# Two graph layers on one core: joint one-hot comparisons, one signal per pair in the sort, and no range checks

**Trace summary.** One profiled execution on the slowest core, in us unless ns is written; L12 is line 12 of the kernel. 1 busy time (PEld: TensorE's weight loads), 2 busy tenths in 40 slices (PEclk: granted clock), 3 DMA queues, 4 the chain that ended last, 5 costly groups with the idle time before them and its releaser, 6 DMA issues.

```text
span 2987.7 us, 42134 instructions
## 1 busy us (share of the span) xinstructions
PE 1988.3 (67%) x10220; PEld 1747.8 (59%) x10220; DVE 1644.8 (55%) x5782; ACT 893.0 (30%) x2543; POOL 2127.5 (71%) x2168
## 2 busy tenths in 40 slices
PE   2677778885333333322998558888787688888775
PEld 1355556554333333312887358888787488887774
DVE  9988887775322222247555245544544754455455
ACT  0044445554000000001110334444443444444441
POOL 3777677777777777778777777777775377777771
PEclk9999999999555555555555766666766666667775
DMA  2000000001323222330000144444444344444442
GB/s 85 2 4 5 5 5 5 5 5 40 104 76 79 79 76 77 80 31 1 2 2 2 45 124 128 129 132 128 128 130 97 94 129 128 131 129 128 129 118 30
DMA packets 127587, 211.06 MB, mean 71 GB/s; under 512 B 59466, under 2 KB 70412, under 8 KB 126988
## 3 DMA queue, kind: packets, MB, share of 16 engines
q0 software_dynamic: 82944, 146.87, 19.0%
q1 hardware_dynamic: 44428, 61.51, 7.7%
HBM read 193.75 MB, written 14.47 MB: 70 GB/s over the span
## 4 chain that ended last, share of the span: by engine, by line
POOL 48%; issue 18%; DVE 14%; PE 10%; DMA 5%; ACT 4%; POOLq 0%; ACTq 0%; DVEq 0%; SPq 0%
POOL arena L1157 14%; POOL kv L801 12%; POOL grouped_d L598 11%; POOL kv L1157 11%; PE PS L534 4%; DVE arena L386 4%; DMA arena<-kv_d,S 3%; PE PS L507 2%; DMA kv<-kv_d,S 2%; PE PS L489 2%; ACT arena L556 1%; PE PS L530 1%; ACT arena L562 1%; ACT arena L561 1%; DVE arena L383 1%
## 5 line engine op out<-in xcount | busy, mean ns | idle before, releaser
L1157 POOL DMA_INDIRECT arena<-kv_d,S x528 | 518.4, 982 | 160.8 <-issue 155.0
L598 POOL DMA_INDIRECT grouped_d<-pay,rows x416 | 430.9, 1036 | 170.0 <-issue 131.5
L1259 PE MATMUL PS<-work,R 128*128 128x128 f32 x1760 | 538.3, 403 | 15.5 <-DVE work L1194 14.9
L801 POOL DMA_INDIRECT kv<-kv_d,S x440 | 425.9, 968 | 140.4 <-issue 130.7
L1249 PE MATMUL PS<-arena,work 128*128 x1760 | 385.3, 387 | 208.8 <-DVE work L1177 181.3
L589 POOL DMA_INDIRECT sorted_d<-S,rows x416 | 402.7, 968 | 149.9 <-issue 132.1
L1157 POOL DMA_INDIRECT kv<-kv_d,S x352 | 342.7, 974 | 175.3 <-issue 105.4
L1249 PEld LDWEIGHTS PS<-arena,work 128*128 128x128 f32 x1760 | 334.2, 283 | 220.4 <-issue 219.5
L881 PE MATMUL PS<-R,work 128*128 x880 | 216.0, 427 | 339.8 <-DVE work L843 338.5
L881 PEld LDWEIGHTS PS<-R,work 128*128 128x128 f32 x880 | 195.8, 327 | 360.2 <-issue 360.2
L1259 PEld LDWEIGHTS PS<-work,R 128*128 128x128 f32 x1760 | 390.6, 273 | 22.9 <-issue 22.6
(11 more groups left out here) (253 smaller groups left out, 2959.6 us busy)
## 6 DMA issues: line engine op xcount, KB each, us to landing
work<-segT_d SPq DMA_DIRECT2D x165, 256.0 KB, 3.5
kv<-kv_d,S POOLq DMA_INDIRECT x792, 2.6
arena<-kv_d,S POOLq DMA_INDIRECT x528, 2.9
grouped_d<-pay,rows POOLq DMA_INDIRECT x416
sorted_d<-S,rows POOLq DMA_INDIRECT x416
kv_d<-arena SPq DMA_DIRECT2D x12, 512.0 KB, 2.9
sorted_d<-S SPq DMA_DIRECT2D x1, 2200.0 KB, 7.8
S<-sorted_d SPq DMA_DIRECT2D x1, 2200.0 KB, 8.8
```

The lines of the kernel that those rows point to most:

```text
L598: gp.indirect_dma_start(out=grouped_d, out_offset=bass.IndirectOffsetOnAxis(ap=rows1[0:n, t:t + 1], axis=0), in_=pay1[0:n, t, :], in_offse ...
L801: gp.indirect_dma_start(out=kv[:, g % SLOTS, j, 0:2 * D0], out_offset=None, in_=kv0_d, in_offset=bass.IndirectOffsetOnAxis(ap=S0[:, t, 1:2 ...
L1157: gp.indirect_dma_start(out=ring[s][:, j, :], out_offset=None, in_=kv1_d[l], in_offset=bass.IndirectOffsetOnAxis(ap=S1[:, t, 1:2], axis=0) ...
L1259: nc.tensor.matmul(PS[:, ds(blocks[g % 3][j] * DM, DM)], R[:, s, j, :], vw[:, n % 3, j, :], start=False, stop=True, skip_group_check=True)
```

**Starting point.**

| what | value |
| --- | --- |
| time, median of 3 (lowest to highest) | 2987.62 us (2984.12 to 2990.12) |
| the profiled execution: its time, its span | 2989.49 us, 2987.7 us |
| TensorE matmul busy | 1988.3 us (67%) |
| VectorE busy | 1644.8 us (55%) |
| ScalarE busy | 893.0 us (30%) |
| GpSimd busy | 2127.5 us (71%) |
| chain that ended last, largest shares | GpSimd 48%, issue 18%, VectorE 14%, TensorE 10% |

**Reference program.**

```python
edge_index = jnp.stack([src, dst])
h = jnp.maximum(_layernorm(x, axis=-1), 0.0)
x = x + _L0_gnn_ref(h, edge_index, edge_attr_8, ...)   # groups edges by dst
h = jnp.maximum(_layernorm(x, axis=-1), 0.0)
x = x + _L1_gnn_ref(h, edge_index, ...)                # groups edges by src, two layers
# L0: 8 heads of 8
logits = jnp.sum(q[dst_e] * k[src_e], axis=-1) * scale + attn_bias
attn = _segment_softmax(logits, dst_e, E)              # with the maximum of each node
out = segment_sum(v[src_e] * attn[..., None], dst_e, E).reshape(E, EMBED) @ Wo + bo
# L1, each of two layers: 4 heads of 32
att = jnp.exp(jnp.clip(jnp.einsum('ehd,ehd->eh', q[rows], k[cols]), -10.0, 10.0))
att = att / (segment_sum(att, rows, nvar)[rows] + 1e-08)
embeds = _layer_norm(segment_sum((att[..., None] * v[cols]).reshape(-1, D_MODEL), rows, nvar) + embeds, ...)
```

**Change tried.** The low-digit one-hots of a group become one comparison of 128 x 512 elements with a broadcast low digit, which is now float16. In the second pass of the first sort the semaphores of ranks, of first places and of diagonals count pairs of columns instead of columns, and ranks have none of their own. The edge-wise one-hots R of pass B become one comparison a group; those of pass C move from ScalarE (five operations a group) to VectorE (one). The run-time range checks of the register loads of block numbers go.

```diff
-            for j in range(EG):
-                done = nc.vector.tensor_scalar(B16[:, b, j, :], iota16[:, :], klo[:, g * EG + j:g * EG + j + 1],
-                                               None, ALU.is_equal)
-            done.then_inc(s_oh, 1)
+            nc.vector.tensor_tensor(B16[:, b, :, :], iota_l, klo[:, cols].unsqueeze(2).to_broadcast([P, EG, P]),
+                                    ALU.is_equal).then_inc(s_oh, 1)
...
-                    since(dve, s_first, c - 1)
-                    dve.wait_ge(s_bc, u + 1)
+                    if k == 0:
+                        since(dve, s_first, u - 1)
+                        dve.wait_ge(s_bc, u + 1)
                     nc.vector.scalar_tensor_tensor(
...
-                        accum_out=rank[:, s, j:j + 1]).then_inc(s_rank, 1)
-                    dve.wait_ge(s_look, u + 1)
-                    nc.vector.scalar_tensor_tensor(
...
+                        accum_out=rank[:, s, j:j + 1])
+                    if k == 0:
+                        dve.wait_ge(s_look, u + 1)
+                    done = nc.vector.scalar_tensor_tensor(
...
+                    if k == 1:
+                        done.then_inc(s_first, 1)
...
-                    pe.wait_ge(s_diag, 2 * u + 2)
-                    since(pe, s_rank, 2 * u - 2)
+                    pe.wait_ge(s_diag, u + 1)
+                    since(pe, s_first, u - 1)
...
         def load_tensor(table, g, most):
             _, got = nc.values_load_multi_w_load_instructions(
-                table[:, g * TG:(g + 1) * TG], min_val=0, max_val=most, engines=[mybir.EngineType.PE])
+                table[:, g * TG:(g + 1) * TG], min_val=0, max_val=most, engines=[mybir.EngineType.PE],
+                skip_runtime_bounds_check_because=CLAMPED)
...
-                for j in range(TG):
-                    t = g * TG + j
-                    done = nc.vector.tensor_scalar(R[:, g % SLOTS, j, :], iota[:, :], seg0[:, t:t + 1], None,
-                                                   ALU.is_equal)
-                done.then_inc(s_R0, 1)
+                nc.vector.tensor_tensor(R[:, g % SLOTS, :, :], iota_t4,
+                                        seg0[:, g * TG:(g + 1) * TG].unsqueeze(2).to_broadcast([P, TG, P]),
+                                        ALU.is_equal).then_inc(s_R0, 1)
...
+            def one_hot(g):
+                n = l * NG + g
+                since(dve, s_sum1, n - SLOTS + 1)
+                nc.vector.tensor_tensor(R[:, n % SLOTS, :, :], iota_t4,
+                                        seg1[:, g * TG:(g + 1) * TG].unsqueeze(2).to_broadcast([P, TG, P]),
+                                        ALU.is_equal).then_inc(s_R1, 1)
+
             one_hot_t(0)
             for g in range(NG):
                 if g + 1 < NG:
                     one_hot_t(g + 1)
                 logits(g)
+                one_hot(g)
                 if g > 0:
                     weigh(g - 1)
...
         def c_scalar(act, l):
-            def one_hot(g):
...
-                for j in range(TG):
-                    t = g * TG + j
-                    done = nc.scalar.activation(R[:, s, j, :], iota[:, :], ACT.Abs, scale=-1.0,
-                                                bias=seg1[:, t:t + 1])
-                done.then_inc(s_dist1, 1)
-                act.wait_ge(s_dist1, n + 1)
-                nc.scalar.activation(R[:, s, :, :], R[:, s, :, :], ACT.Relu, scale=-1.0,
-                                     bias=ones[:, 0:1]).then_inc(s_R1, 1)
```

More of the change, by code:

```diff
@@ L32 @@
 FAR = -1000
+CLAMPED = "the vector engine clamps the block numbers to the last block"
 EARLY, BESIDE, BETWEEN = 104, 0, 8
@@ L119, in build @@
         digit_i = take(EC, dt=i32)
-        khi = take(EC, dt=f16)
-        klo, keyc = take(EC), take(EC)
+        khi, klo = take(EC, dt=f16), take(EC, dt=f16)
+        keyc = take(EC)
         A16 = take(2, EG, HI, dt=f16)
@@ L128, in build @@
         Hs = take(2, P)[0:HI]
-        scr, scr2 = take(2, 2 * P), take(2, P)
+        scr, scr2 = take(2, 2, 2 * P), take(2, 2, P)
         rank, first = take(QUAD, EG), take(QUAD, EG)
@@ L239, in build @@
         s_bc = sem("s_bc")
-        s_rank = sem("s_rank")
         s_look = sem("s_look")
@@ L311, in build @@
         s_clear = sem("s_clear")
-        s_dist1 = sem("s_dist1")
         s_R1 = sem("s_R1")
@@ L379, in build @@
         iota_h = iota16[:, 0:HI].unsqueeze(1).to_broadcast([P, EG, HI])
+        iota_l = iota16[:, :].unsqueeze(1).to_broadcast([P, EG, P])
         def onehots(g, b):
@@ L429, in sort_vector @@
                     dve.wait_ge(s_h, g * (EG // 2) + 1)
-                    since(dve, s_first, g * EG)
+                    since(dve, s_first, g * (EG // 2))
                     onehots(g + 1, 1 - b)
@@ L434, in sort_vector @@
                     u, k = c // 2, c % 2
-                    since(dve, s_first, c - 1)
-                    dve.wait_ge(s_bc, u + 1)
+                    if k == 0:
+                        since(dve, s_first, u - 1)
+                        dve.wait_ge(s_bc, u + 1)
                     nc.vector.scalar_tensor_tensor(
-                        scr[:, k, 0:(k + 1) * P], KEYS[u % 2][:, 0:(k + 1) * P], keyc[:, c:c + 1],
+                        scr[:, u % 2, k, 0:(k + 1) * P], KEYS[u % 2][:, 0:(k + 1) * P], keyc[:, c:c + 1],
                         ones_below[:, (1 - k) * P:2 * P], ALU.is_equal, ALU.mult,
-                        accum_out=rank[:, s, j:j + 1]).then_inc(s_rank, 1)
-                    dve.wait_ge(s_look, u + 1)
-                    nc.vector.scalar_tensor_tensor(
-                        scr2[:, k, :], LOOK[u % 2][:, k * P:(k + 1) * P], 1.0, B16[:, b, j, :], ALU.mult, ALU.mult,
-                        accum_out=first[:, s, j:j + 1]).then_inc(s_first, 1)
+                        accum_out=rank[:, s, j:j + 1])
+                    if k == 0:
+                        dve.wait_ge(s_look, u + 1)
+                    done = nc.vector.scalar_tensor_tensor(
+                        scr2[:, u % 2, k, :], LOOK[u % 2][:, k * P:(k + 1) * P], 1.0, B16[:, b, j, :], ALU.mult, ALU.mult,
+                        accum_out=first[:, s, j:j + 1])
+                    if k == 1:
+                        done.then_inc(s_first, 1)
                     if 0 <= c - QUAD * EG < 3 * (2 * NB + 1):
@@ L452, in rows_vector @@
             more = MORE[q % 2]
-            dve.wait_ge(s_first, (q + 1) * QUAD * EG)
+            dve.wait_ge(s_first, (q + 1) * QUAD * EG // 2)
             dve.wait_ge(s_more, q + 1)
@@ L531, in sort_tensor @@
                                      start=True, stop=True).then_inc(s_bc, 1)
-                    since(pe, s_first, 2 * u - 2)
                     for j in range(2):
@@ L553, in sort_scalar, with diagonals @@
             act.wait_ge(s_key, 1)
-            def diagonal(c):
-                nc.scalar.activation(diag[:, c % (2 * EG), :], ident16[:, :], ACT.Copy,
-                                     scale=keyc[:, c:c + 1]).then_inc(s_diag, 1)
+            def diagonals(u):
+                for c in (2 * u, 2 * u + 1):
+                    done = nc.scalar.activation(diag[:, c % (2 * EG), :], ident16[:, :], ACT.Copy,
+                                                scale=keyc[:, c:c + 1])
+                done.then_inc(s_diag, 1)
             def transposed(g, b):
@@ L566, in table @@
                 nc.scalar.copy(Hs[:, slot, :], H).then_inc(s_hs, 1)
-            for c in range(EG):
-                diagonal(c)
+            for u in range(EG // 2):
+                diagonals(u)
             table(1, 0)
@@ L579, in sort_scalar @@
                         since(act, s_bc, u - 1)
-                        diagonal(2 * u + EG)
-                        diagonal(2 * u + EG + 1)
+                        diagonals(u + EG // 2)
                 if g + 1 < NEG:
@@ L888, in a_scalar @@
                 nc.scalar.copy(values[:, g * TG:(g + 1) * TG, :], kv[:, g % SLOTS, :, D0:2 * D0]).then_inc(s_vc, 1)
+        iota_t4 = iota[:, :].unsqueeze(1).to_broadcast([P, TG, P])
         LGT = S0[:, :, 2:W0P].rearrange("p t h -> p h t")
@@ L1209, in c_scalar @@
         def c_scalar(act, l):
-            def one_hot(g):
-                n = l * NG + g
-                s = n % SLOTS
-                since(act, s_sum1, n - SLOTS + 1)
-                for j in range(TG):
-                    t = g * TG + j
-                    done = nc.scalar.activation(R[:, s, j, :], iota[:, :], ACT.Abs, scale=-1.0,
-                                                bias=seg1[:, t:t + 1])
-                done.then_inc(s_dist1, 1)
-                act.wait_ge(s_dist1, n + 1)
-                nc.scalar.activation(R[:, s, :, :], R[:, s, :, :], ACT.Relu, scale=-1.0,
-                                     bias=ones[:, 0:1]).then_inc(s_R1, 1)
-            if l == 0:
-                act.wait_ge(s_seg1, 1)
-            one_hot(0)
             for g in range(NG):
                 n = l * NG + g
-                if g + 1 < NG:
-                    one_hot(g + 1)
```

(4 more changed lines are left out.)

**Effect.** Slower: a run takes 2.5% more time than it did.

The changed kernel takes 3064.15 us (median of 8 runs, 3057.82 to 3065.87) against 2989.70 us for the kernel before in the same comparison: a ratio of 1.0249, 95% interval 1.0238 to 1.026, so 2.5% slower. The profiled execution's span is 3062.6 us, 74.9 us more than before.

The account below looks back on a forecast made before the run. GpSimd's issuing of 2152 indirect DMAs was taken to bound the kernel, so gains come only where it waits or VectorE slows it. 22 + 3 - 1.5, about 23 us, gave 2964 us, range 2945 to 2983.

Parts of the forecast that it names:

- 22 us gained in the sort: First sort: row numbers come early enough that GpSimd sets the pace, taking 22 of the 25 us of its waits.
- 3 us gained beside pass B: Second scatter, beside pass B: fewer small VectorE operations may give GpSimd 3 us.
- 1.5 us lost in the layers: Layers: 0.69 us a group moves to VectorE, absorbed by its gather waits except about 0.7 us at each layer's end.
- That GpSimd's issuing bounds the kernel: Whole kernel: GpSimd issues 2152 indirect DMAs one after the other, and the diff removes none.
- the strongest way to a slower kernel: Layers: each of 220 new one-hots holds one gather 0.65 us, adding 143 us, about 3107 us; slower given 0.06.
- The row that was read as an oddity of the scans: Profile rows cited for the slower case: a scatter beside long scans takes 1.63 us instead of 0.97.
- The float32 product taken as evidence for the length of a joint comparison: VectorE: one comparison over 512 elements should take about 0.69 us, as the float32 product of that size does.
- The joint comparison's own gain for VectorE: Sort: one comparison for four saves VectorE 0.08 us in each of 104 groups, 8 us in each of two passes.
- The joint signals: Sort: they save further VectorE waits, helping row numbers come early; no separate size given.
- off the path, as forecast: Register loads' range checks: they are on TensorE's queue, off the path; no term in the sum.

**Why the forecast of a faster kernel was wrong.**

The main cause, shown: the kernel ends with GpSimd's row of 2152 indirect DMAs, and an indirect DMA that begins while VectorE runs an instruction with two operands in SBUF waits until that instruction ends. The change made such instructions long, 0.69 us each, and put them beside three of GpSimd's four stages: the first sort, the scatters beside pass B (the first graph layer's weighted sums) and the gathers of pass C (the two layers that follow). Beside pass B the scatters went from about 0.98 to 1.41 us. With only the index row that this one-hot compares with moved to PSUM, at the same length and pace, they took 1.02 us and the kernel 3017.86 us instead of 3064.15; with all one-hots as they had been, and the rest of the change kept, it took 2985.83 us against 2987.56 before.

Of the 78.3 us that the joint one-hots cost (3064.15 less 2985.83), pass B's account for 46.3 (index row in PSUM) and pass C's for 28.3 (back on ScalarE, 3035.84 us). The 3.7 us that remain would be the first sort's, which was not run alone; they are no larger than what the comparisons leave uncertain. The profile says much the same: GpSimd was 5.3 us late after the sort and pass A (the first layer's gathers), lost 42.9 us more beside pass B and 26.6 us more in the layers.

The Trainium skill's page "SBUF — State Buffer", section "Who interferes with whom", says that a VectorE instruction with two SBUF inputs contends with a GpSimd instruction that reads SBUF, and it calls the port pair that the two share an exclusive lock. The trace agrees: the wait lasts to the end of the instruction, with 447 ns of delay against 446 ns of one-hot left. The same section of the Trainium skill's page reports a probe in which tensor_tensor did not stall a DMA, and gives as an inferred reason that descriptor generation needs only the write interface. Here tensor_tensor held 104 indirect DMAs for 46.4 us, and the measurement decides; these DMAs also take their row numbers from SBUF, and no run shows which part of a DMA it is that waits.

The forecast added up 22 us gained in the sort, 3 us gained beside pass B and 1.5 us lost in the layers, and so 2964 us. Measured were losses in all three places. What failed in each is one step: VectorE's operations were priced by their number and by VectorE's own time, and the time for which a longer one holds GpSimd's DMAs stood in the sum at nothing; it was named only as another way that things could go.

Point by point:

- That GpSimd's issuing bounds the kernel was right: its last gather ended 74.8 us later and the kernel 74.9 us later.
- The step with the largest error: fewer small VectorE operations beside the second scatter (the one beside pass B) were to give GpSimd 3 us. The joint one that replaced them cost 46.3 us. The short operations were the good ones. Cut into four, with both operands still in SBUF and more VectorE time in all (0.89 against 0.69 us a group), the scatters take 1.02 us and the kernel 3027.34 us, beside 2993.03 for the kernel before in that comparison.
- The move to VectorE in the layers was to cost 1.5 us at their ends, because VectorE had time to spare. VectorE did have it; the 28.3 us fell on GpSimd, whose gathers went from 0.98 to about 1.01 us. An engine with spare time is not free where it can hold another one up.
- The mechanism was named, as the strongest way to a slower kernel, from a scatter of 1.63 us beside long scans, and given little weight (0.06 for any slower time). Its price, 0.65 us for each of 220 one-hots and 143 us in all, was too high for the layers (28.3 us, or 0.13 us each), since only a gather that begins under one waits (92 of 880 did, and took 0.30 us more), and it left out pass B and the sort. The row that was read as an oddity of the scans was the rule. The float32 product taken as evidence for the length of a joint comparison has one operand in PSUM, and 141 gathers that began under it after the change lost nothing; it could not show the price.
- In the sort the forecast took 22 us of GpSimd's waits as gain. The joint comparison's own gain for VectorE, 8 us in each of the sort's two passes, was right for the first: the first row numbers came at 165.4 instead of 174.1 us. In the second pass it was 3.6 us: the last came at 698.2 instead of 710.5. But the same instruction delayed the 104 early scatters beside the counting by 15.6 us (198.5 instead of 182.9), so GpSimd came to the row numbers later than they did; its waits for them fell from 17.8 to 0.6 us and still its sort ended 11.7 us later, since the sort's own scatters also took 11.1 us more. Its wait of 6.7 us for the sorted table went too, and after pass A's gathers it was still 5.3 us late, where 22 us had been forecast as gain.
- The joint signals (one semaphore count per pair of columns) gave nothing. With them and without the joint comparisons the last row numbers came 0.4 us earlier and GpSimd waited for them 17.7 us. VectorE waits in the second pass for TensorE's lookup matmuls, 39.2 us between 420 and 700 us before and 40.5 us after, and not for its own signals.
- The range checks are off the path, as forecast: without them and with the old one-hots nothing was gained. Yet taking them out made the loss larger. Without checks a pass B group takes 1.71 us, and a delayed scatter with its issue 1.41 + 0.30 = 1.71 us too: the two ran in step and nearly every scatter began early in a one-hot. With the checks back the kernel took 3034.22 us, 29.9 us less, with scatters of 1.12 us.

**What to carry to other kernels.**

Where GpSimd's indirect DMAs set the end, count the VectorE instructions with two SBUF operands that run beside them, and keep each short, or put one operand in PSUM: joining four of them into one saves VectorE 0.2 us a group and can cost GpSimd 0.4 us a DMA. Count long tensor_scalar operations on SBUF too: in the kernel before, one of 0.48 us held the 108 gathers that began under it by 107 ns on the mean. Before an operation moves to an engine with spare time, look in the trace at which other engine's instructions lengthen when an operation of that kind, with operands in the same memories, is under way. A release of one engine (here TensorE without checks) can bring two others into step, so that a collision that was rare falls on every turn.

**What the runs showed of the hardware that was not expected.**

- An indirect DMA is held only at its start: under the joint one-hot of pass B its extra time is what the instruction has left 0.12 us after the DMA began (447 and 446 ns on the mean of 104). A VectorE instruction that begins later in the DMA costs it nothing: in the layers a gather that began at 1904.84 us took 0.95 us under a one-hot that began at 1904.87. Of the gathers that began just after a one-hot, those up to 0.03 us after its start were not held, and one 0.04 us after it took 514 ns more.
- Whether one operand of the comparison lay in PSUM or in SBUF did not change VectorE's own time (684 and 685 ns for 128 x 512 float32), and changed GpSimd's by 0.4 us.
- Such a delay can lock two engines in step. Once the scatter waits to the one-hot's end, its next start falls into the next one-hot, as long as the groups come every 1.71 us; at about 2.15 us the step is lost and the mean scatter falls from 1.41 to 1.12 us.
